# Graph stage and FFN joined into one program: the FFN's first steps run on batch 0 and hold the rest of the graph stage

## The edit

The two blocks `prepare` and `ffn_attention` become one, `graph_ffn_attention`, so each engine passes from one stage to the next by semaphores alone. The row scales are worked out in two parts: batch 0 (`settle(0)`) ahead of the FFN's step 0, batches 1 to 3 (`settle(1)`) in step 2. The statistics of batch 1, the graph sums and statistics of batches 2 and 3, and all work on the third weight after its magnitudes (scale, rounding, signs, transposes, evictions) are placed between the chunks of steps 0 to 2 (`between`, and the lines added to TensorE's `tile_step`). The buffers are laid out anew so that both stages fit side by side: the graph sums of batches 2 and 3 use two PSUM banks in place of four, the third weight's transposes three in place of four, one buffer of deviations in place of two. The column sums of `w_down` move from step 1 to step 2, their copy from 2 to 3, and four constant fills of GpSimd from step 1 to step 4. Steps 3 onward, attention and the last product otherwise stay as they were.

```diff
...
+    def h0(t):
+        return HA if t == 0 else HB if t == 1 else H0[:, t % 2, :, :]
+    def sum_bank(i):
+        return ps[:, i % 4 if i < 2 * TB else 2 + i % 2, :]
+    def turn_bank(k):
+        return ps[:, 4 + (k % 4 if k < 2 * NW else (k - 2 * NW) % 3), :]
...
 # ScalarE
-            magnitudes(2, (0, 1))
+            magnitudes(2, (0,))
             deviations(0)
-            magnitudes(2, (2, 3))
-            deviations(1)
-            act.wait_ge(ws_ok, 3)
-            ternary(2, (0, 1))
-            deviations(2)
-            ternary(2, (2, 3))
-            deviations(3)
-            evacuate(2, range(1, 8, 2))
+            magnitudes(2, (1, 2, 3))
+            def between(i, c):
+                if (i, c) == (0, 0):
+                    deviations(1)
+                    act.wait_ge(ws_ok, 3)
+                elif (i, c) == (0, 1):
+                    weight_rounded(2, (0, 1))
+                elif (i, c) == (0, 2):
+                    weight_rounded(2, (2, 3))
+                elif (i, c) == (0, 3):
+                    weight_signs((0, 1))
+                elif (i, c) == (1, 0):
+                    weight_signs((2, 3))
+                elif (i, c) == (1, 1):
+                    deviations(2)
+                elif i == 1:
+                    evacuate(2, (2 * c - 3,))
+                    if c == 3:
+                        evacuate(2, (5, 7))
+                elif (i, c) == (2, 1):
+                    deviations(3)
...
+                    if i < 3:
+                        between(i, c)
...
 # TensorE
-            total(2)
-            graph(2)
-            graph(3)
-            turned(2, range(8))
+            pe.wait_ge(late, 32)
...
+                if i == 0:
+                    total(2)
+                if i == 2:
+                    evacuated(pe, 2 * NW + 2)
+                    evacuated(pe, 2 * NW + 5)
...
+                        if i == 0 and c == 0:
+                            pe.wait_ge(xup, TB + 2)
...
+                    if i < 2:
+                        graph(2 + i, (c,))
+                    if i == 1 and c >= 2:
+                        turned(2, ((0, 1, 2), (3, 4))[c - 2])
                 if i == 1:
+                    turned(2, (5, 6, 7))
+                if i == 2:
+                    evacuated(pe, 3 * NW - 2)
+                    evacuated(pe, 3 * NW - 1)
                     for q in range(IT):
                         ins = pe.matmul(Dn, ONESB, m["WDT"][:, q, :], start=q == 0, stop=q == IT - 1)
                     ins.then_inc(cs_ps, 1)
...
 # VectorE (add_rows and row_stats are the two halves of the old add)
+            def settle(n, few):
+                v.drain()
+                v.wait_ge(gr_ok, 3 + n)
+                v.tensor_tensor(t0[:, few], mxp[:, few], rstd[:, few], ALU.mult)
...
+                v.scalar_tensor_tensor(out=m["XQS"][:, few], in0=t1[:, few], scalar=QB, in1=rstd[:, few], op0=ALU.mult, op1=ALU.mult)
+                v.drain()
+            def between(i, c):
+                if i == 0:
+                    if c == 0:
+                        weight_scale(2)
+                    else:
+                        add_rows((2 * TB + c - 1,))
+                    if c == 2:
+                        deviation(1)
+                elif i == 1:
+                    add_rows((2 * TB + 3 + c,))
+                    if c == 0:
+                        row_stats(2)
+                    if c == 2:
+                        deviation(2)
+                        evacuate(2, (0,))
+                    if c == 3:
+                        evacuate(2, (2,))
+                        add_rows((NT - 1,))
+                        evacuate(2, (4, 6))
+                elif c == 0:
+                    row_stats(3)
+                elif c == 2:
+                    deviation(3)
+                elif c == 3:
+                    settle(1, slice(TB, NT))
...
             evacuate(1, range(4))
-            add(0)
+            add_rows(range(TB))
+            row_stats(0)
             evacuate(1, range(4, 8))
+            add_rows(range(TB, 2 * TB))
             deviation(0)
-            add(1)
-            weight_scale(2)
-            add(2)
-            deviation(1)
-            add(3)
-            deviation(2)
-            deviation(3)
...
-            evacuate(2, range(0, 8, 2))
-            v.drain()
+            settle(0, slice(0, TB))
...
             scaled(0)
             v.drain()
             rounded()
-            v.drain()
+            row_stats(1)
+            v.wait_ge(late, 32)
             steps(tile_step)
```

More of the change, by code:

```diff
@@ L138, in round_e4m3, with after, column, tile @@
     return v.tensor_tensor(o, t, mg, ALU.subtract)
-def prepare(nc, stack, mem, base, ps, m, x, ctx_in, wq, wk, gamma, w_gate, w_up, w_down, w_out, eye, had):
+def after(i, n):
+    return not isinstance(i, int) or i >= n
+def column(t, i):
+    return t[:, i:i + 1] if isinstance(i, int) else t[:, bass.ds(i, 1)]
+def tile(t, i):
+    return t[:, i, :] if isinstance(i, int) else t[:, bass.ds(i, 1), :].rearrange("p a d -> p (a d)")
+NLD = 16 * 2 * len(PAIRS)
+def load_stacks(sp, m, d, b):
+    for j, (qp, kp) in enumerate(PAIRS):
+        rows = slice(HD * j, HD * (j + 1))
+        for src, dst, w in ((m["QD"][qp], m["QS"], 2 * G * HD), (m["KD"][kp], m["KS"], 2 * HD)):
+            sp.dma_start(dst[rows, d, :, :], src[w * d:w * (d + 1), bass.ds(b * S, S)]
+                         .rearrange("(h r) s -> r h s", r=HD)).then_inc(m["ld"][d], 16)
+def graph_ffn_attention(nc, stack, mem, base, ps, m, x, ctx_in, wq, wk, gamma, w_gate, w_up, w_down, w_out, eye, had):
     sem = lambda n: stack.enter_context(nc.semaphore(n))
@@ L155, in prepare @@
     bad = a.take([4])
-    BEST, PICK, IOTA = (a.take([NT, 9]) for _ in range(3))
+    BEST, CHOICE, IOTA = (a.take([NT, 9]) for _ in range(3))
     PART = a.take([3, 4])
@@ L792, in after @@
-def after(i, n):
-    return not isinstance(i, int) or i >= n
-def column(t, i):
-    return t[:, i:i + 1] if isinstance(i, int) else t[:, bass.ds(i, 1)]
-def tile(t, i):
-    return t[:, i, :] if isinstance(i, int) else t[:, bass.ds(i, 1), :].rearrange("p a d -> p (a d)")
-NLD = 16 * 2 * len(PAIRS)
-def load_stacks(sp, m, d, b):
-    for j, (qp, kp) in enumerate(PAIRS):
-        rows = slice(HD * j, HD * (j + 1))
-        for src, dst, w in ((m["QD"][qp], m["QS"], 2 * G * HD), (m["KD"][kp], m["KS"], 2 * HD)):
-            sp.dma_start(dst[rows, d, :, :], src[w * d:w * (d + 1), bass.ds(b * S, S)]
-                         .rearrange("(h r) s -> r h s", r=HD)).then_inc(m["ld"][d], 16)
@@ L842, in ffn_attention @@
     XC = a.take([S])
-    st, mv = a.take([TB, 6]), a.take([TB, 2])
-    var = a.take([TB])
+    st4, mv4 = a.take([TB, 6]), a.take([TB, 2])
+    var4 = a.take([TB])
     EARLY = 6 * G * HD
@@ L912, in units, with radix_select @@
             step(u, u % KV, B, False, u - 1 < NG, u - 2 < NG, True)
+    def radix_select(v):
+        ib, ic, icb, iK, iF = (q.bitcast(I32) for q in (best, cand, cbits, keep, f0))
+        ibit = bit.bitcast(I32)
+        v.memset(ib, 0)
+        v.memset(ibit, -2 ** 31)
+        with v.Fori(0, 32):
+            v.drain()
+            v.tensor_scalar(ic, ib, ibit[:, 0:1], None, ALU.bitwise_or)
+            v.drain()
+            v.tensor_scalar(iF, ic, -1, 31, ALU.bitwise_xor, ALU.arith_shift_right)
+            v.drain()
+            v.tensor_scalar(iF, iF, -2 ** 31, None, ALU.bitwise_or)
+            v.drain()
+            v.tensor_tensor(icb, ic, iF, ALU.bitwise_xor)
+            v.drain()
+            for i in range(NT):
+                v.tensor_scalar(CMP[:, i, :], SIM[:, i, :], cbits[:, i:i + 1], 0.0, ALU.is_ge, ALU.add,
+                                accum_out=cnt[:, i:i + 1])
+                v.drain()
+            v.tensor_scalar(iK, cnt, TOPK - 0.5, -1.0, ALU.is_ge, ALU.mult)
+            v.drain()
+            v.tensor_scalar(iK, iK, ibit[:, 0:1], None, ALU.bitwise_and)
+            v.drain()
+            v.tensor_tensor(ib, ib, iK, ALU.bitwise_or)
+            v.tensor_scalar(ibit, ibit, 1, None, ALU.logical_shift_right)
+        v.drain()
+        v.tensor_scalar(iF, ib, -1, 31, ALU.bitwise_xor, ALU.arith_shift_right)
+        v.drain()
+        v.tensor_scalar(iF, iF, -2 ** 31, None, ALU.bitwise_or)
+        v.drain()
+        v.tensor_tensor(icb, ib, iF, ALU.bitwise_xor)
+        v.drain()
     with nc.Block() as block:
@@ L916, in _, with chunk, context, rows @@
         def _(sp):
+            def chunk(n, q):
+                w, tiles = ((w_gate, IT), (w_up, IT), (w_down, KT))[n]
+                few = slice(q * tiles // 4, (q + 1) * tiles // 4)
+                sp.dma_start(RAW[:, q, :].rearrange("p (t h) -> p t h", t=tiles // 4),
+                             w.rearrange("(t p) h -> p t h", p=P)[:, few, :]).then_inc(w_ld[n][q], 16)
+            sp.dma_start(m["EYE"], eye).then_inc(const, 16)
+            def context(b):
+                sp.dma_start(m["CTX"][:, b * TB:(b + 1) * TB, :],
```

(354 more changed lines are left out.)

680 lines of the change are left out of this document (146 added, 534 removed).

## What the kernel has to compute

```python
x = x + graph(ctx, layernorm(x), Wq, Wk, gamma)         # x: (4, 512, 512), 4 batches of 4 tiles of 128 rows
x = x + ffn(layernorm(x), w_gate, w_up, w_down)         # I = 2048
x = x + attention(layernorm(x), ctx, ctx)
x = x + fp8_product(layernorm(x), weight)

def graph(h, adj, Wq, Wk, gamma_raw):
    sim = mean over 4 heads of (h Wq^T)(h Wk^T)^T / sqrt(d)          # per batch, 512 x 512
    A = sigmoid(sim) * (sim >= k-th largest of its row)              # k = 153
    A = (A + A^T) / 2
    return (1 - gamma) * adj + gamma * A

def ffn(x, w_gate, w_up, w_down):
    gate, up = act_quant(x) @ ternary(w_gate)^T, act_quant(x) @ ternary(w_up)^T
    return act_quant(hadamard(silu(gate) * up)) @ ternary(w_down)^T

# act_quant: 8 bits, scale from each row's largest magnitude
# ternary(w): round(w / mean|w|) clipped to -1..1, times mean|w|; the mean is over the whole weight
```

## Where the time went without the edit

| | before |
|---|---|
| median of 3 runs | 972.92 us |
| profiled execution | 974.49 us, its span 972.6 us |
| TensorE busy | 794.0 us (82%) |
| VectorE busy | 815.5 us (84%) |
| ScalarE busy | 686.6 us (71%) |
| GpSimd busy | 321.0 us (33%) |
| mean granted TensorE clock | 0.923 of full speed |

### Its profile

How to read it: one execution, slowest core, us unless ns; L and a number is a source line. 1 busy time by engine, 2 the same in 40 slices (tenths; PEclk the granted TensorE clock), 3 DMA queues, 4 the chain that set the end, 5 groups by cost and what they waited for, 6 DMA issues and landing times. The chain is left out here.

```text
span 972.6 us, 14023 instructions
## 1 busy us (share of the span) xinstructions
PE 794.0 (82%) x4695; PEld 384.5 (40%) x4731; DVE 815.5 (84%) x1249; ACT 686.6 (71%) x1153; POOL 321.0 (33%) x513
## 2 busy tenths in 40 slices
PE   7302176688999999998887999999999999988844
PEld 3102065345666666665632333332333233322222
DVE  5889987499999999998576888889888888899785
ACT  3879769436787887877736777777777667766765
POOL 6153301200334443443235333332333333333324
PEclk9756598699999999999897999999999999999969
DMA  9403140000010011011941222332332332000078
GB/s 315 171 0 123 51 174 1 1 0 1 1 34 19 16 34 33 1 33 34 128 68 34 42 43 43 43 42 43 43 43 43 43 42 43 2 2 2 2 209 137
DMA packets 49527, 51.90 MB, mean 53 GB/s; under 512 B 7600, under 2 KB 38320, under 8 KB 48944
## 3 DMA queue, kind: packets, MB, share of 16 engines
q1 hardware_dynamic: 44080, 46.42, 21.0%
q0 software_dynamic: 5376, 4.59, 3.1%
HBM read 34.34 MB, written 16.25 MB: 52 GB/s over the span
## 5 line engine op out<-in xcount | busy, mean ns | idle before, releaser
L1021 ACT ACTIVATE mem<-ps 128x512 f32<-128x512 f32 x512 | 281.1, 611 | 109.7 <-PE ps L1144 106.7
L1455 DVE TENSOR_REDUCE mem<-ps 128x2 f32<-128x1024 f32 x256 | 306.2, 1222 | 62.1 <-PE ps L1165 56.4
L1144 PE MATMUL ps<-mem 99*128 99x512 bf16 x512 | 179.4, 385 | 7.1 <-ACT mem L1021 4.7
L1165 PE MATMUL ps<-mem 96*128 96x512 bf16 x512 | 155.1, 384 | 15.2 <-DVE mem L1455 14.8
L1185 PE MATMUL ps<-mem 128*32 128x512 f32 x1024 | 136.2, 605 | 0.0
L1144 PEld LDWEIGHTS ps<-mem 99*128 99x128 bf16 x512 | 48.8, 97 | 168.4 <-ACT mem L1021 107.7
L1371 DVE TENSOR_TENSOR mem<-mem 128x1024 f32<-128x1024 f32 x64 | 78.5, 1226 | 0.0
L1370 DVE TENSOR_TENSOR mem<-mem 128x1024 f32<-128x1024 f32 x64 | 78.0, 1219 | 0.3
L1121 PE MATMUL ps<-mem 128*128 128x128 f32 x512 | 73.6, 288 | 3.3 <-ACT mem L974 3.2
L1112 PE MATMUL ps<-mem 128*128 128x512 bf16 x255 | 66.6, 383 | 4.4 <-DVE mem L1435 4.2
L1356 POOL TENSOR_TENSOR mem<-mem 128x256 f32<-128x256 f32 x32 | 25.1, 785 | 135.4 <-DVE mem L1494 135.4
(11 more groups left out here) (244 smaller groups left out, 1358.4 us busy)
## 6 DMA issues: line engine op xcount, KB each, us to landing
mem<-q_parts SPq DMA_DIRECT2D x96, 128.0 KB, 4.1
q_parts<-mem SPq DMA_DIRECT2D x24, 256.0 KB, 3.0
mem<-in_x SPq DMA_DIRECT2D x4, 1024.0 KB, 9.7
mem<-in_L_ffn_w_gate SPq DMA_DIRECT2D x4, 1024.0 KB, 14.4
mem<-in_L_ffn_w_up SPq DMA_DIRECT2D x4, 1024.0 KB, 6.6
mem<-in_L_ffn_w_down SPq DMA_DIRECT2D x4, 1024.0 KB, 6.7
out<-mem SPq DMA_DIRECT2D x16, 256.0 KB, 3.0
out<-mem POOLq DMA_DIRECT2D x16, 256.0 KB, 3.9
```

Source lines behind the costliest of these rows:

```text
L1021: act.activation(PT[:, g % 2 * TB + n // G, n % G, :], ST[:, BANKS[n], :], ACT.Exp, scale=HD ** -0.5).then_inc(e_ok, 1)
L1144: pe.matmul(ST[:, BANKS[n], :], KS[0:ROWS, d, k, t * P:(t + 1) * P], QS[0:ROWS, d, G * k + j, :], start=True, stop=True).then_inc(st_ps, 1)
L1165: ins = pe.matmul(SM[half(u, c)][:, h, :], QS[0:KROWS, d, G * k + 2 * (c % 2) + h, t * P:(t + 1) * P], KS[0:KROWS, d, k, :], start=True, s ...
L1455: v.tensor_reduce(MX[:, g % 2, 2 * (c % 2):2 * (c % 2) + 2, c // 2:c // 2 + 1], SM[half(u, c)], AX.X, ALU.max, negate=True).then_inc(mx_ok, 1)
```

## Measured

The edit saved 0.71% of the run time.

The kernel after the change takes 965.05 us (median of 10 runs, 962.65 to 965.63); the kernel before took 970.74 us in the same 10 rounds (968.89 to 974.46). The ratio is 0.9929 with a 95% interval of 0.9911 to 0.9946, so the change saves 6.9 us of 970.7. The two medians alone differ by 5.7 us, but the median before is no steady figure: six of its ten executions lie between 968.9 and 970.9 us and four between 972.9 and 974.5. Its profiled one (974.49 us) was longer than all ten, so the two traces differ by more than the timing does: their spans are 972.6 and 963.2 us.

A forecast was written before the change was run, and what follows sets the result against it. VectorE bounds the stretch, idle 22.5 of 82 us; 145 + 22 + 24 + 23 plus 1.5 us ends near 216 us instead of 227, a gain of about 11 us. Predicted 962.5 us, range 955 to 969 us.

The forecast's parts named there:

- the sum: From 145 us to the end of step 2: 145 + 22 + 24 + 23 plus 1.5 us, near 216 us, before 227.
- The main cause: Between 145 and 227 us: VectorE idle for 22.5 us, the time the change can save; gain about 11 us.
- Step 0: First FFN step, from 145 us: start of 5 us, then some 17 us waiting for ScalarE; 22 us in the sum.
- the FFN's step 1: Second FFN step: about 22 us of VectorE work plus 2 us of waits for the last transposes; 24 us.
- Step 2: Third FFN step: grows from 17 to about 23 us, plus 1.5 us for the column sums' copy moved there.
- ScalarE as the pace: Step 0 waits for ScalarE's deviations, rounding and first signs between Silus, some 17 us; VectorE idle roughly 10 us.
- The way to lose: Steps 0 to 2: mutual waits stall a further 15 us, TensorE's clock falls again, kernel takes 978 us; slower given 0.07.
- The later stages: After step 2: they keep their pace, so all of the gain of about 11 us reaches the end.

## Afterwards

### Why the prediction was right about the gain and too high on its size

The forecast was 962.5 us, a gain of some 11 us; the kernel takes 965.05 us, and the comparison with the kernel before gives 6.9 us. Part of that closeness is luck. The three FFN steps in the sum were sized about 3 us too long, 4 us too short and 2.5 us too short, which cancels in part. And the time is missed by less (2.6 us) than the gain (4 us), as the forecast started from 972.92 us for the kernel before, which took 970.74 us in the comparison.

**The main cause was named rightly: waiting time of VectorE, filled by overlapping two stages.** Between 145 us and the FFN's step 3 VectorE was idle for 22.5 us before and is idle for 16.2 us after, with busy times of the whole kernel unchanged (815.5 and 815.3 us), and step 3 begins 7.5 us earlier (226.91 and 219.42 us). Both halves of the overlap are needed, as they are placed here. With one block but the old order of work the kernel took 0.9985 of the time before (0.9967 to 1.0002); with only the third weight's work between the chunks 0.9984 (0.9964 to 1.0005), since VectorE then waits for ScalarE's rounding; with only the graph sums between them 1.0014 (0.9994 to 1.0033), since VectorE then sits idle for 12.36 us ahead of the FFN while ScalarE rounds and takes the signs. The change, which has both, is at 0.9929 (0.9911 to 0.9946). So the joining of the blocks by itself accounts for about 1.5 of the 6.9 us (the interval allows none to 3.2 us), and the overlap for the rest.

**Step 0 was sized 3 us too long.** I took 22 us for it, from 145 us on, with all of ScalarE's extra work, the first pair of signs too, ahead of the step's last product. It took 19.3 us: the four products start at 150.31, 154.35, 158.56 and 162.92 us, and the signs run behind the fourth Silu.

**The term of the sum that failed is the FFN's step 1, given 24 us and measured at 28.1 us.** The sum had only 2 us of waits in it, for the last transposes of the third weight, and nothing for a wait of TensorE on ScalarE. But the 3.9 us of signs did not vanish with step 0: they stood ahead of ScalarE's copy of tile 1's transposed rows. TensorE waited 4.23 us for that copy, then ran the next 4.6 us at a mean granted clock of 0.63 (four matmuls in 1.89 us in place of 1.03 us), and VectorE waited 2.98 us for its first product. Moving the copy ahead of the signs, and nothing else, shortened step 1 from 28.1 to 25.7 us and the stretch up to step 3 from 75.5 to 72.2 us in the traces. It gave 961.99 us, 0.9892 of the time before (0.9860 to 0.9923). By the ratios that is 3.6 us less than the change (0.37% of 970.7 us), which would be most of the difference between forecast and result, though the two intervals overlap, so the timing alone does not show it. The rest of the miss in this step is VectorE's work, 23.5 us where I counted 22.

The Trainium skill, in "TensorE: Matmul & The Clock Gate", Part 1, has the array at 1.2 GHz when idle or cold and at 2.4 GHz when busy. The trace agrees on the two levels, 1.00 and 0.50 of full speed, and on an idle stretch ahead of the low one. The fall came late, though: through the 4.23 us of waiting the granted clock reads 1.00, the four gate matmuls behind it still took 1.05 us, and from 169 to 171 us it is 0.50.

**Step 2 was 2.5 us too short in the sum:** 24.5 us with the column sums' copy, and 27.0 us measured. VectorE was busy for 23.6 us of it. It waited 1.39 us for the first product, which came after a 3.05 us wait of TensorE in the last transposes and at a granted clock of 0.50; the other 2 us of idle time are many short gaps, the longest of 0.43 us. I had left waits nearly out of this step.

**ScalarE as the pace was half right.** I had its inserted work, some 17 us, set the length of step 0. With the rounding and the signs of the third weight left out and cheap fills in their place, the chunks of step 0 went from 4.0 to 4.4 us each down to 3.5 us, which is TensorE's own work of gate, up and graph sum, and step 3 began 3.9 us earlier. But 15.6 us of ScalarE's time were gone. Even with the 1.1 us added back by which the fills delayed the first product, some 5 us were gained, so about two thirds of that work had cost nothing. By the timing that kernel is 0.9909 (0.9880 to 0.9938), not told apart from the change. In the traces, moving one copy ahead of 3.9 us of signs gained 3.3 us, nearly as much as leaving all 15.6 us out: what ScalarE's work costs depends on where it stands more than on how long it is.

**The way to lose did not come about.** I had priced mutual stalls of graph sums, transposes and Silus at 15 us more than planned; the plan was missed by 3.9 us (step 3 begins at 219.4 us where the terms give 215.5). TensorE's low clock did come back. Apart from the FFN's start, where it was low before the change too (0.59 from 180 to 190 us then, 0.50 from 145 to 151 us now), it fell twice: behind the 4.23 us wait in step 1, and from 189 to 195 us around the 3.05 us wait at the seam of steps 1 and 2, where 24 transposes took 2.74 us in place of 1.50 us.

**The later stages** keep their pace, as forecast: from step 3 on both kernels take 17.3 to 17.4 us for a step. The traces differ by 9.4 us in their spans and by 7.5 us at step 3. The other 1.9 us can't be put down to the change: from the start of step 3 to the end of the trace the seven kernels, which do the same work there, take between 743.1 and 745.7 us (745.7 before, 743.8 after), and the 743.1 us belong to the kernel with only the graph sums between the chunks, which gained nothing.

### What to carry to other kernels

When two stages are overlapped, what each engine's filler stands in front of matters more than its length: before placing a long instruction of one engine, ask which short instruction behind it another engine needs (here a 0.6 us copy behind 3.9 us of signs). Look for work for each engine that waits: here either half of the overlap alone gave nothing (0.9984 and 1.0014 of the time before), and both together 0.9929. Size each step by its longest chain of waits, and add what TensorE may lose in clock after a wait (here four matmuls in 1.89 us in place of 1.03 us).

### What the runs showed of the hardware

- A wait of 4.23 us on TensorE was followed by a granted clock of 0.63 over the next 4.6 us. The first group of four matmuls still took 1.05 us, the second 1.89 us in place of 1.03 us. In the kernel without that wait the clock stayed at 1.00 from 162.6 to 172.0 us.
- While GpSimd filled four tiles (128x2048 bf16, 7.81 us in all), one VectorE instruction from memory to memory (the rounding of tile 0, 128x512 f32) took 1.94 us, and 0.43 us without the fills. Other VectorE work beside the same fills hardly changed: batch 1's four statistics took 2.47 us with them and without, the scaling of tile 1 0.61 and 0.54 us. The Trainium skill, in "SBUF — State Buffer", section "SBUF: two separate sides", says that VectorE in a mode that uses two ports and GpSimd share one pair of ports: whichever starts first holds it for its whole instruction, and the other is blocked. The 1.94 us agree with that: the first fill, 1.95 us long (7.81 / 4), began at 144.13 us, the rounding at 144.48 us, and it ended 0.3 us behind that fill. That the rounding runs in such a mode is not shown by a run here.
